# Reordering GpSimd's weighted x, gate and roots against the splitting of weight tiles, with two smaller moves on ScalarE and VectorE, in a fused Mamba2-and-expert layer

## What was changed

On GpSimd, `weigh_x(k + 1)` and `gate(k)` of a slot now stand before the `lo_c` of the weight tiles, and the unit's `root` stands after both. The roots of the layer norms' statistics, which closed a slot, are collected in `roots` and done a slot later, between `weigh_x` and `gate`. On ScalarE, where a slot rounds weight tiles, the `hi` of this slot's pair is done within the slot, ahead of `hi_o` and `hi_c`, and no longer near the beginning of the next slot. On VectorE `mean_squares` stands before `scale_c` and no longer behind it. No instruction is added or taken out.

```diff
--- before.py
+++ after.py
@@ -1072,13 +1072,18 @@
                     hi_c(n)
                 hi_o(0)
                 silu("x", 2)
+
+                def splits(k):
+
+                    return is_pair(k) and any(is_split(*w_by[n]) for n in brought[k])
+
                 for k in SLOTS:
                     u, p = divmod(k, XC)
                     if k > 0 and is_pair(k + 1):
                         silu_gate(k + 1)
                     if k == NPAIR:
                         square(k - 1)
-                    if is_pair(k - 1):
+                    if is_pair(k - 1) and not splits(k - 1):
                         hi(k - 1)
                     if p == SCORE + 2 and u + 1 < UNITS:
                         copy_bt(u + 1)
@@ -1109,6 +1114,8 @@
                         copy_xT(at["ft"][k])
                     if is_pair(k - 1) and p != 0:
                         square(k - 1)
+                    if splits(k):
+                        hi(k)
                     if 0 <= k + 1 < BS:
                         hi_o(k + 1)
                     if extra_of(k):
@@ -1473,11 +1480,13 @@
                         scores(1)
                     if is_pair(k + 2):
                         convolve("x", k + 2)
+                    if 0 < k < NPAIR and p == 0:
+                        mean_squares(u - 1)
                     if is_pair(k + 1):
                         scale_c(k + 1)
                     if k > NPAIR - 2:
                         sum_squares(k - 1)
-                    if k > 0 and p == 0:
+                    if k == NPAIR:
                         mean_squares(u - 1)
                     if extra_of(k):
                         convolve(*extra_of(k))
@@ -1657,30 +1666,9 @@
                 for n in FIRST[3:] + brought[-2]:
                     lo_c(n)
                 weigh_x(0)
-                for k in SLOTS:
-                    u, p = divmod(k, XC)
-                    if is_pair(k - 1):
-                        lo(k - 1)
-                    if is_pair(k - 1) and p == 0 and k < NPAIR:
-                        sum_squares(k - 1)
-                    if k == 0:
-                        weigh_x(1)
-                        gate(0)
-                    for n in brought[k - 1]:
-                        if is_split(*w_by[n]):
-                            lo_c(n)
-                    if k > 0 and is_pair(k + 1):
-                        weigh_x(k + 1)
-                    if k > 0 and p == 0:
-                        root(u - 1)
-                    if k > 0 and is_pair(k):
-                        gate(k)
-                    if is_pair(k - 1) and p != 0 and k < NPAIR - 1:
-                        sum_squares(k - 1)
-                    if k in at["soft_s"]:
-                        add_ln(at["soft_s"][k])
-                    if k in at["f_out"]:
-                        add_x1(at["f_out"][k])
+
+                def roots(k):
+
                     if k in at["ff"]:
                         root_f(at["ff"][k], 2)
                     if k in at["add_1"]:
@@ -1689,6 +1677,30 @@
                         root_f(at["f_stats"][k], 0)
                     if k in at["x_stats"]:
                         root_x(at["x_stats"][k])
+
+                for k in SLOTS:
+                    u, p = divmod(k, XC)
+                    if is_pair(k - 1):
+                        lo(k - 1)
+                    if is_pair(k - 1) and p == 0 and k < NPAIR:
+                        sum_squares(k - 1)
+                    if is_pair(k + 1):
+                        weigh_x(k + 1)
+                    roots(k - 1)
+                    if is_pair(k):
+                        gate(k)
+                    for n in brought[k - 1]:
+                        if is_split(*w_by[n]):
+                            lo_c(n)
+                    if k > 0 and p == 0:
+                        root(u - 1)
+                    if is_pair(k - 1) and p != 0 and k < NPAIR - 1:
+                        sum_squares(k - 1)
+                    if k in at["soft_s"]:
+                        add_ln(at["soft_s"][k])
+                    if k in at["f_out"]:
+                        add_x1(at["f_out"][k])
+                roots(max(SLOTS))
                 root_f(LAST, 0)
                 root_f(LAST + 1, 0)
                 root_f(LAST, 1)
```

## The program it belongs to

```python
x = L0_attn_input_states                       # (4, 512, 512)
x = x + _layernorm(_L0_attn_ref(_layernorm(x), ...))
x = x + _layernorm(_L0_ffn_ref(_layernorm(x), ...))

def _L0_attn_ref(input_states, in_proj_w, conv_w, conv_b, dt_bias, A_log, D, norm_w, out_w):
    proj = input_states @ in_proj_w.T          # gate 8192, x 8192, B 1024, C 1024, dt 128
    xBC = silu(conv1d(xBC, conv_w) + conv_b)   # causal, 4 taps
    y = _ssd(hs, A, Bm, Cm, D, dt, dt_bias)    # chunked scan over 128 heads
    g = y * silu(gate)
    gg = g.reshape(b, l, G, GS)                # 8 groups of 1024
    var = mean(gg * gg, axis=-1, keepdims=True)
    g = (gg * rsqrt(var + EPS)).reshape(b, l, INTER) * norm_w
    return g @ out_w.T
```

## The kernel as it stood

| | value |
|---|---|
| median of 3 runs | 3297.2 us (3296.18 to 3299.36) |
| profiled execution | 3297.53 us, its span 3295.4 us |
| TensorE matmul busy | 3253.3 us, 99% of the span |
| ScalarE (ACT) busy | 2617.8 us, 79% |
| VectorE (DVE) busy | 2403.7 us, 73% |
| GpSimd (POOL) busy | 1537.2 us, 47% |
| mean granted TensorE clock | 0.997 |

### Profiler output for the unedited kernel

The page is one execution under the profiler, slowest core; times in us unless marked ns, Lnnn a source line. Parts: engine busy times, 40 slices in busy tenths (PEclk is TensorE's granted clock), DMA queues, the critical chain, the costliest instruction groups (busy, mean ns, idle before and its releaser), DMA issues.

```text
span 3295.4 us, 60652 instructions
## 1 busy us (share of the span) xinstructions
PE 3253.3 (99%) x20816; PEld 2651.8 (80%) x20816; DVE 2403.7 (73%) x4137; ACT 2617.8 (79%) x5073; POOL 1537.2 (47%) x1357
## 2 busy tenths in 40 slices
PE   7999999999999999999999999999999999999998
PEld 6888888878878878888887877888888788888885
DVE  7777777887777777777677776777767777666667
ACT  7999999899777777778777777778887777787782
POOL 4666776765444434433344433434433443333444
PEclk9999999999999999999999999999999999999999
DMA  7888888777766566656666565666666565666661
GB/s 265 287 285 288 291 300 278 273 266 274 245 215 208 201 202 226 216 205 217 209 224 209 204 206 198 228 214 212 209 216 229 202 215 205 213 208 219 226 219 55
DMA packets 272942, 746.80 MB, mean 227 GB/s; under 512 B 29952, under 2 KB 99840, under 8 KB 272512
## 3 DMA queue, kind: packets, MB, share of 16 engines
q1 hardware_dynamic: 272640, 742.93, 65.8%
HBM read 627.47 MB, written 115.34 MB: 225 GB/s over the span
## 4 chain that ended last, share of the span: by engine, by line
PE 91%; DVE 5%; issue 2%; ACT 1%; POOL 1%; DMA 0%; DVEq 0%; POOLq 0%; ACTq 0%
PE pA L604 46%; PE pO L673 20%; PE pY L629 7%; PE pW L652 5%; PE pY L640 5%; PE pW L615 4%; DVE conv L1149 2%; PE pA L777 1%; PE pY L699 1%; DVE S L1184 1%; DVE xdt L1197 0%; PE pW L690 0%; PE pY L707 0%; PE pA L759 0%; PE pA L723 0%
## 5 line engine op out<-in xcount | busy, mean ns | idle before, releaser
L604 PE MATMUL pA<-xT,Wc 128*128 128x512 f32 x6876 | 1706.3, 397 | 14.3 <-DVE conv L1149 7.9
L604 PEld LDWEIGHTS pA<-xT,Wc 128*128 128x128 f32 x6876 | 1264.4, 188 | 289.4 <-issue 25.0
L673 PE MATMUL pO<-Wo,gT 128*128 128x512 f32 x3072 | 777.6, 402 | 3.0 <-POOL gT L1599 1.4
L1149 DVE SCALAR_TENSOR_TENSOR conv<-pA,par,conv 128x511 f32<-128x511 f32 x954 | 712.2, 747 | 71.3 <-ACT conv L884 48.7
L673 PEld LDWEIGHTS pO<-Wo,gT 128*128 128x128 f32 x3072 | 565.0, 189 | 131.0 <-issue 12.5
L925 ACT ACTIVATE S<-S,tok 128x128 f32<-128x128 f32 x2048 | 627.7, 389 | 8.3
L1580 POOL TENSOR_TENSOR xw<-xdt,tok 128x384 f32<-128x384 f32 x256 | 222.2, 868 | 770.4 <-DVE xdt L1197 770.4
L1599 POOL TENSOR_TENSOR gT<-y,gT 128x512 fp32r<-128x512 f32 x256 | 348.1, 1360 | 486.7 <-ACT gT L964 486.3
L1205 DVE SCALAR_TENSOR_TENSOR y<-hsT,par,pY 128x512 f32<-128x512 f32 x256 | 190.8, 746 | 355.9 <-PE pY L640 355.9
L1608 POOL TENSOR_TENSOR ssq<-ssq,sq 128x512 f32<-128x512 f32 x222 | 314.3, 1416 | 291.5 <-ACT sq L977 290.9
L909 ACT ACTIVATE sgate<-pA 128x512 f32<-128x512 f32 x255 | 151.2, 593 | 357.7 <-PE pA L604 252.0
(11 more groups left out here) (192 smaller groups left out, 3262.0 us busy)
## 6 DMA issues: line engine op xcount, KB each, us to landing
Wc<-scratch_wc SPq DMA_DIRECT2D x432, 512.0 KB, 5.9
S<-scratch_cum SPq DMA_DIRECT2D x256, 512.0 KB, 4.4
EC<-scratch_ec SPq DMA_DIRECT2D x512, 192.0 KB, 5.8
Wo<-scratch_wo SPq DMA_DIRECT2D x192, 512.0 KB, 5.2
scratch_wc<-Wc SPq DMA_DIRECT2D x144, 512.0 KB, 4.9
scratch_wo<-Wo SPq DMA_DIRECT2D x64, 512.0 KB, 6.0
raw<-in_wc SPq DMA_DIRECT2D x73, 256.0 KB, 6.4
base<-in_wc SPq DMA_DIRECT2D x71, 256.0 KB, 6.2
```

Of the source, the lines that this page charges most:

```text
L604: mm = pe.matmul(bank_of[n][:, :], Wc[:, w % NW, wl, k, :], xT[:, (u // GROUPS) % 2, xl, k, :], start=(m == 0), stop=(m == 3 * KT - 1))
L673: mm = pe.matmul(pO[c][:, :], gT[:, gl, c * P:(c + 1) * P], Wo[:, q % NO, wl, :], start=(p == 0 and m == 0), stop=(p == XC - 1 and m == 2))
L1149: ins = dve.scalar_tensor_tensor(out=conv[:, t % 2, s:], in0=bank_of[n][:, 0:SEQ - s], scalar=tap_of(kind, q, TAPS - 1 - s), in1=conv[:, t ...
```

## A guess before measuring

The prediction took TensorE to bound the kernel where the change acts. From 3297.2 us it took off 1.4 us for the gT wait, giving 3295.8, put about +1 back, and stated 3296.3 us, range 3290.5 to 3300.0.

## Timing with the edit

The kernel needs nearly the same time, 0.22% more.

The changed kernel takes 3304.0 us (median of 19 runs, 3302.1 to 3307.2) against 3297.23 us of the kernel before beside it (19 runs, 3295.02 to 3299.36). The ratio is 1.0022, 95% interval [1.0015, 1.0029]: slower by 6.8 us. The profiled execution is the longest of the 19 (3307.2 us), with a span of 3304.9 us, 9.5 us over that of before. Of these 9.5 us, 6.2 are idle time of TensorE (48.3 us in all and not 42.1) and 3.3 are busy time.

What follows compares the result with a forecast made beforehand.

Steps and rivals of the forecast that it cites:

- TensorE bounds, so the gain is at most what it still waits for: In the loop, time can fall only by TensorE's remaining waits: 5.2 us in the weight-splitting stretch, 7.4 us in the rest.
- 1.4 us wait for the subtracted gT in the first slot: At the loop's first slots, TensorE's wait for the subtracted part of gT was counted as a gain of 1.4 us.
- Perhaps 0.2 us each at seven unit boundaries: At unit boundaries, the root behind two or three subtractions may delay VectorE's accumulation, costing TensorE perhaps 0.2 us each.
- about +1: Loss added back to 3295.8 us in the forecast's sum, after naming possible root delays at seven unit boundaries.
- Later subtractions still land well before their projection: In split slots, the later `lo_c` of weight tiles was to end well before its projection in the next slot.
- ScalarE's early rounding of gT: Within a slot, `hi` would come some 3 us earlier, releasing nothing earlier on TensorE in the steady loop.

## Afterwards

### Why the prediction was wrong

The prediction was 3296.3 us, no change; measured were 3304.0 us against 3297.23 us.

The loop has one slot for each pair of heads, and eight slots make a unit. In the first 64 slots weights are split, and there GpSimd subtracts the rounded part from each weight tile.

The main cause of the loss: these subtractions, moved behind weighted x and gate, now run while VectorE multiplies and scales operands in SBUF at the end of a slot, and the two engines stretch each other. From 60 to 865 us VectorE's product of decays and C (EC, 128x768) went from a mean of 1080 ns to 1460 ns, its rest of the output weights from about 1.00 to 1.30 us, and GpSimd's subtraction from about 1.48 to 1.64 us. VectorE was busy for 60.8 us more with the same instructions, 42 us of that in this stretch. TensorE pays for it at the unit boundaries only, in two ways:

- In a unit's first slot GpSimd is late. Two subtractions and the unit's root behind them are stretched, VectorE's accumulation of the unit's output waits for the root (0.99 us in slot 8), the state stands behind it, and TensorE waited 0.3 to 0.7 us for the state at the first six boundaries.
- In a unit's second slot VectorE is late, or a weight tile. Where VectorE also scales a norm's input or works on the softplus, these took 1.49 us and not 0.54, 1.52 and 1.40 us and not 0.42 and 0.43; TensorE waited 0.9 us for a tile in slots 33 and 41, and 2.01 us for the state behind slot 49.

With fills that read nothing in place of the subtractions, at the same places and of about the same length, the changed order was 0.08% above the kernel before [-0.01%, 0.18%] and not 0.22% [0.15%, 0.29%], and the EC product took 991 ns. At the first three boundaries the loss of 1.1, 1.1 and 0.6 us was gone.

The Trainium skill, in "SBUF — State Buffer", section "Who interferes with whom", states that a VectorE instruction with two SBUF inputs contends with a GpSimd instruction that reads SBUF and not with one that only writes it; for the EC product the subtractions against the fills show just that. The same section of the Trainium skill also states that the later of the two blocks until the first has ended; here 0.95 us became at most 2.12 us, 1.17 us more, about the 1.29 us of one subtraction.

Point by point:

- **"TensorE bounds, so the gain is at most what it still waits for" was right** as a bound on the gain. It said nothing of a loss, and the sum took the same figure for both.
- **The 1.4 us wait for the subtracted gT in the first slot did go**, as forecast. But nothing was gained: in that slot the rounding of gT stands ahead of ScalarE's rounding of the output weights, VectorE's instruction behind it takes 1.25 us and not 0.75, and TensorE waited 3.38 us for the state where it had waited 0.79 us. Four slots in, the changed kernel was 0.5 us behind.
- **"Perhaps 0.2 us each at seven unit boundaries" is the term that failed.** It said that the unit's root, now behind two or three subtractions, would delay VectorE's accumulation. That happened, and by itself it cost nothing: with fills, which keep the root at its new place, three of the boundaries lost nothing. With the subtractions each boundary cost 0.6 to 2.0 us, 9.5 us in all in the profiled execution; about 1.7 us of these are an estimate for 3.4 us at the clock level of 1.2 GHz, right behind TensorE's 2.01 us wait. The forecast took every instruction at its old duration (subtractions of "about 1.4 us") and asked only what would come later. It did not ask what else would be running beside it. The kernel before shows the price, in the loop's first slot, where the same product that takes 0.95 us beside an idle GpSimd meets a subtraction:

```profile
52.63 3.24 POOL L1570 TENSOR_TENSOR Wc<-raw,Wc 128x512 fp32r<-128x512 f32 x2
52.87 1.87 DVE L1214 TENSOR_TENSOR EC<-EC,CT 128x768 f32<-128x768 f32 x1
```

- **The sum itself does not add up.** 3295.8 us and "about +1" is 3296.8 us, and seven boundaries of 0.2 us are 1.4 us, which gives 3297.2 us. Neither comes near the measured 3304.0 us.
- **"Later subtractions still land well before their projection" was nearly right**: TensorE waited 2.4 us for them. It is so only because the change also puts the unit's root behind them. With the subtractions alone moved behind root and gate, these waits were 16.5 us and the kernel took 3319.91 us.
- **ScalarE's early rounding of gT was called harmless; that holds only together with the early gate.** Taken back alone it leaves 3302.7 us, the same within the measurement. At the seventh boundary it does cost something: TensorE waited 1.52 us for the state there, 1.25 us with fills, and under 0.2 us with the rounding taken back. With GpSimd's old order beside it the kernel took 3323.59 us, since the rounding of the output weights then waits behind a late gate (7 waits, 23.0 us).

What stays open: with fills 1.5 us lie between the two orders, with overlapping intervals. The traces put this remainder at the fourth and fifth boundary, 1.3 us each, where a scaling of 0.54 us took 2.27 us beside the fills; no run takes it away. What the later norms' roots and VectorE's earlier sum of squares did was not tried alone.

### What to carry to other kernels

When a group of GpSimd instructions is moved, look at what VectorE runs at the new place, and price the instructions of both engines there from rows in which the two overlapped, and not by their short time. A late move is cheap only in slots with room: here the first two slots of each unit had little, and they paid for all. And two moves in one change may depend on each other, so undoing one alone can be worse than both: 3323.59 us against 3304.0 us.

### What the runs showed of the hardware

Which VectorE instructions can be stretched beside GpSimd is sharply divided, in the two profiles together. Those that read PSUM keep their time within 0.02 us however much they overlap (convolution 0.75 us, `y` 0.75 us, the scaling of x by dt 0.68 us), and the statistics stay at 0.66 to 0.70 us. The large products of two SBUF tiles and the scalings from SBUF to SBUF do not (EC 0.95 to 2.12 us, decayed scores 1.22 to 2.36 us, scalings from 0.42 to 1.52 us). Beside fills, which only write, a scaling of 0.54 us took 2.27 us, while most EC products kept their 0.95 us. GpSimd is stretched as well: three subtractions that take 3.80 us in a row in the kernel before took 5.16 us, and the root of a unit 1.54 us and not 1.02.
